# Cross-attention with the key projection one iteration earlier, key packs in two DMA queues, sums normalised in pieces and maxima ahead of scores

## The chip, the cores and the metric

The kernel runs on one core of one Trainium2 chip (trn2). The metric is the device time of one execution in microseconds, the median of three runs. Engines: TensorE (PE in the profile, its weight load PEld), VectorE (DVE), ScalarE (ACT), GpSimd (POOL) and SyncE (SP), which only issues DMAs.

## What is computed

Thirty-two samples of 100 tokens with 128 channels pass through four transformer layers, conditioned on a context of 1444 tokens per sample. Layers 0 and 1 hold self-attention, cross-attention and an MLP, layer 2 an attention with a mixture of experts, layer 3 a cross-attention. The change touches the three cross-attentions, which are this (16 heads of width 8):

```python
def mha(q, k, v):
    B, Nq, C = q.shape
    d = C // H
    qh = q.reshape(B, Nq, H, d)
    kh = k.reshape(B, k.shape[1], H, d)
    vh = v.reshape(B, v.shape[1], H, d)
    scores = jnp.einsum('bqhd,bkhd->bhqk', qh, kh) / jnp.sqrt(jnp.asarray(d, q.dtype))
    attn = jax.nn.softmax(scores, axis=-1)
    out = jnp.einsum('bhqk,bkhd->bqhd', attn, vh)
    return out.reshape(B, Nq, C)
```

k and v are the context times a 128x128 weight each. In layers 1 and 3 the context is layer-normalised first, in layer 3 also modulated by a scale and a bias per sample.

## The kernel before

`build` runs sixteen stages one after the other. `cross_attend` (L733) is one of them three times: cross0, cross1 and cross3, the last two with `normed=True`. In it every engine has a program of its own, and semaphores order them. `run` (L833) calls the engine's `period` once for each iteration b, from -3 to 32, with the middle of them in a hardware loop of three bodies. An iteration holds work for four samples: maxima of sample b+1, scores and values of sample b (and the rest of b-1), preparation of sample b+2, loading of b+3. It has NU = 24 steps u, a step being one chunk of 128 keys and one half of the heads, and the table of constants at L756 to L762 says in which step something else stands between.

The names, with their lines:

- **Loading.** GpSimd's queue loads the context of sample b+3: `load_tokens` (L908) in cross1 and cross3, `load_channels` (L915) in cross0, 704 KB and 64 KB each.
- **Normalising** (cross1, cross3): `statistics` (L1162) on VectorE in steps 11 to 20, `normalise` (L921) on GpSimd.
- **Projecting** on TensorE: `turn` (L1015) transposes the tokens in steps 3 to 5, `project_k` (L1023) in 6 to 8 (cross0: 3 to 5), `project_v` (L1032) in 11 to 13. ScalarE evicts each: `channels`, `keys`, `values_in` (L1099 to L1132).
- **Splitting.** `split` (L497) on GpSimd takes the fp32 keys and queries apart into three bf16 parts each: cast, subtract, cast, subtract. It waits until the packs of the sample before have landed (L944).
- **Packing.** DMAs put the parts into `kx` and `qx`, with the six products (`TERMS`) of parts side by side in the partitions so that one bf16 matmul sums them. SyncE issues them (L878 to L890): per sample two zero fills, twelve q transfers and twelve key packs `cross_k_packed<-cross_k_part` of 192 KB, each with 8 destination partitions of 8 runs. They wait for all of the sample's splits and for `score_ps`, since the scores of sample b-1 still read the buffer up to step 7.
- **Maxima** (L996): eight bf16 matmuls a step, reduced by VectorE at L1193 into `bmax`. The first of an iteration waits for the sample's packs (L998). After the last step L1185 reduces over the chunks, TensorE transposes (`turn_maxima`, step 1), VectorE makes the shift, and SyncE brings it into two rows of `qx` (L867 to L873).
- **Scores** (L1040): eight matmuls a step from step 8 on (`LATE`), over a ring of three PSUM banks that the projections share (`bank_empty`, L971); ScalarE exponentiates at L1140, `values` (L1055) multiplies by v in pairs of steps and sums in one bank.
- **Finishing**: `finish` (L515) divides the sums in step 10 on VectorE.

In a step TensorE's order is: a projection where there is one, then scores, then maxima, then values in every second step.

## Time and profile before

| what | value |
|---|---|
| median of three runs | 7940.8 us (7931.66 to 7952.67) |
| the profiled execution | 7947.68 us, its span 7946.0 us |
| TensorE busy | 4707.8 us (59%) |
| VectorE busy | 3911.6 us (49%) |
| ScalarE busy | 3066.9 us (39%) |
| GpSimd busy | 2071.1 us (26%) |
| mean granted clock of TensorE | 0.747 of 2.4 GHz |

The span goes from the first to the last instruction of the profiled execution; all sums of durations refer to it. A list of waits names who waited, for what, how long in total, how often, and the longest. A timeline row gives the start, how long, the engine, the line and operation, and in brackets the engine's idle time before it and what ended it. Time in the windows is counted from the span's start.

### The profile page before, as it was taken

What the parts mean: (1) busy time and instruction counts of PE and PEld (TensorE: products, weight loads), DVE (VectorE), ACT (ScalarE), POOL (GpSimd) and SP (SyncE); (2) the same over time, 40 slices, a digit from 0 to 9 for tenths busy, and PEclk for the clock granted to TensorE, in tenths of its full rate; (3) what the DMA queues carried; (4) which work ended last, traced back from release to release, by engine and by line L of the source; (5) the groups of instructions that cost most, each with busy time, mean ns of one, the idle gap of its engine ahead of it and who ended that gap; (6) DMA issues with size and microseconds to landing.
All of it is one profiled execution on the core that took longest, in us unless ns stands there. A gap on an engine that the chain in (4) does not pass through costs nothing. (4 is left out here: it accounts for less than half of the span.)

```text
span 7946.0 us, 181852 instructions
## 1 busy us (share of the span) xinstructions
PE 4707.8 (59%) x65296; PEld 2908.4 (37%) x65296; DVE 3911.6 (49%) x7508; ACT 3066.9 (39%) x6506; POOL 2071.1 (26%) x2487
## 2 busy tenths in 40 slices
PE   3644566666655453666566565566674566666666
PEld 2322333333332231343343342245552333334333
DVE  2644555555532453565565563222223565566554
ACT  1212455544432111454454453233211455455443
POOL 1112222222200204444444430000003344344440
PEclk6556888888866555888888886677776788888887
DMA  1203333333200102333333330033101333333331
GB/s 28 39 6 67 69 67 66 67 67 68 65 14 1 36 17 43 64 60 66 64 61 65 65 58 11 4 101 97 49 0 28 62 66 61 62 66 61 65 65 23
DMA packets 328430, 406.33 MB, mean 51 GB/s; under 512 B 164916, under 2 KB 232372, under 8 KB 327448
## 3 DMA queue, kind: packets, MB, share of 16 engines
q1 hardware_dynamic: 307736, 320.46, 20.2%
q0 software_dynamic: 19968, 75.51, 3.8%
q8 instruction: 538, 8.81, 0.5%
q14 instruction: 188, 1.54, 0.1%
HBM read 131.28 MB, written 2.25 MB: 17 GB/s over the span
## 5 line engine op out<-in xcount | busy, mean ns | idle before, releaser
L1193 DVE TRANSPOSE_TENSOR_REDUCE cross_block_max<-cross_psum 128x25 f32<-128x800 f32 x2304 | 2292.3, 1007 | 2113.3 <-PE cross_psum L1006 2096.4
L1140 ACT ACTIVATE cross_prob<-cross_psum 128x400 f32<-128x400 f32 x4608 | 2064.5, 501 | 2043.0 <-PE cross_psum L1050 1918.2
L1006 PE MATMUL cross_psum<-cross_q_packed,cross_k_packed 64*128 64x100 bf16 x18432 | 877.6, 219 | 1371.2 <-DMA cross_k_packed<-cross_k_part 1256.1
L1062 PE MATMUL cross_psum<-cross_prob,cross_v_and_ones 128*32 128x200 f32 x18432 | 1150.6, 371 | 87.8 <-issue 46.6
L1050 PE MATMUL cross_psum<-cross_q_packed,cross_k_packed 64*128 64x100 bf16 x18432 | 883.2, 219 | 496.6 <-ACT cross_prob L1140 318.8
L1006 PEld LDWEIGHTS cross_psum<-cross_q_packed,cross_k_packed 64*128 64x128 bf16 x18432 | 583.8, 102 | 1449.7 <-issue 1044.5
L1050 PEld LDWEIGHTS cross_psum<-cross_q_packed,cross_k_packed 64*128 64x128 bf16 x18432 | 515.4, 100 | 1242.2 <-ACT cross_prob L1140 833.0
L1062 PEld LDWEIGHTS cross_psum<-cross_prob,cross_v_and_ones 128*32 128x32 f32 x18432 | 517.8, 117 | 334.0 <-issue 102.5
L1029 PE MATMUL cross_psum<-cross_ctx_channels,cross_w 128*128 128x512 f32 x576 | 362.8, 715 | 72.3 <-ACT cross_k_rest L1115 41.0
L499 POOL CAST cross_q_part<-q_channels 128x100 bf16 (+1 forms) x96 | 25.6, 266 | 1374.5 <-DMA cross_k_packed<-cross_k_part 1374.5
L1037 PE MATMUL cross_psum<-cross_w,cross_ctx_channels 128*128 128x128 f32 x2304 | 338.5, 291 | 27.3 <-ACT cross_v_and_ones L1119 27.3
L495 POOL TENSOR_TENSOR cross_k_part<-cross_k_rest,cross_k_part 128x512 bf16<-128x512 f32 x288 | 333.1, 1157 | 53.1 <-POOL cross_k_part L494 53.1
L500 POOL TENSOR_TENSOR cross_k_rest<-cross_k_rest,cross_k_part 128x512 f32<-128x512 f32 x288 | 333.1, 1157 | 52.2 <-POOL cross_k_part L499 52.2
L924 POOL TENSOR_TENSOR cross_rstd<-cross_var_eps,cross_minus_half 128x12 f32<-128x12 f32 x64 | 147.1, 2298 | 734.8 <-DVE cross_var_eps L1177 734.5
L1115 ACT ACTIVATE cross_k_rest<-cross_psum,bias_columns 128x512 f32<-128x512 f32 x288 | 197.9, 687 | 346.6 <-PE cross_psum L1029 316.4
L1037 PEld LDWEIGHTS cross_psum<-cross_w,cross_ctx_channels 128*128 128x128 f32 x2304 | 284.2, 194 | 82.8 <-ACT cross_v_and_ones L1119 43.2
L695 ACT ACTIVATE self_prob<-self_psum 100x800 f32<-100x800 f32 x128 | 105.4, 836 | 457.8 <-PE self_psum L666 457.8
L1335 PE MATMUL attend_psum<-attend_prob_turned,attend_ctx_tokens 121*128 121x100 f32 (+1 forms) x768 | 170.7, 420 | 157.6 <-DMA attend_ctx_tokens<-in_ctx_n 157.6
L1119 ACT ACTIVATE cross_v_and_ones<-cross_psum 128x512 f32<-128x512 f32 (+1 forms) x288 | 163.8, 569 | 240.7 <-PE cross_psum L1037 240.7
L499 POOL CAST cross_k_part<-cross_k_rest 128x512 bf16<-128x512 f32 x288 | 175.5, 609 | 274.7 <-ACT cross_k_rest L1115 243.4
L245 POOL MEMSET pre_ln_minus_half<- 100x4 f32 x4 | 0.4, 102 | 905.4 <-POOLq L130 905.4
L1335 PEld LDWEIGHTS attend_psum<-attend_prob_turned,attend_ctx_tokens 121*128 121x128 f32 (+1 forms) x768 | 163.0, 325 | 162.9 <-issue 157.5
(212 smaller groups left out, 5894.3 us busy)
## 6 DMA issues: line engine op xcount, KB each, us to landing
cross_k_packed<-cross_k_part SPq DMA_DIRECT2D x1152, 192.0 KB
cross_ctx_tokens<-in_ctx_n POOLq DMA_DIRECT2D x64, 704.0 KB, 5.5
attend_ctx_channels<-in_ctx_t SPq DMA_DIRECT2D x32, 722.0 KB
cross_ctx_channels<-in_ctx_t POOLq DMA_DIRECT2D x32, 704.0 KB, 6.0
attend_ctx_tokens<-in_ctx_n SPq DMA_DIRECT2D x32, 665.5 KB
cross_q_packed<-cross_q_part SPq DMA_DIRECT2D x1152, 12.5 KB
self_q_packed<-self_q_part SPq DMA_DIRECT2D x192, 50.0 KB
self_k_packed<-self_k_part SPq DMA_DIRECT2D x192, 50.0 KB
```

What stands on the lines that cost most here:

```text
L495: link(pool.tensor_tensor(parts[2], rest, parts[1], ALU.subtract))
L499: link(pool.tensor_copy(parts[0], value))
L500: link(pool.tensor_tensor(rest, value, parts[0], ALU.subtract))
L1006: mm = pe.matmul(flat[:, o:o + TOK], kx[rn][rows, pr, k0:k0 + P], qx[rn][rows, pr, :], start=True, stop=True, tile_position=(a * SLOT, 0))
L1029: pe.matmul(ps[:, bank_of("K", u, t, r), :], W[:, 0:P], xt[:, t * TBLK:(t + 1) * TBLK], start=True, stop=True).then_inc(k_ps, 1)
L1037: mm = pe.matmul(ps[:, bank, c * P:(c + 1) * P], xt[:, k0:k0 + P], W[:, P:2 * P], start=True, stop=True)
L1050: mm = pe.matmul(ps[:, bank_of("S", u, a, r), i // 2 * TOK:(i // 2 + 1) * TOK], kx[rs][rows, pr, k0:k0 + P], qx[rs][rows, pr, :], start=Tr ...
L1062: mm = pe.matmul(ps[32 * j:32 * j + 32, SUM, half_ * 2 * TOK:(half_ + 1) * 2 * TOK], v[rv][:, c0:c0 + 32], prob[:, k % PROBS, :, j * TOK:( ...
L1115: act.activation(krest[:, t * TBLK:(t + 1) * TBLK], ps[:, bank_of("K", u, t, r), :], ACT.Identity, bias=col(bk)).then_inc(k_ready, 1)
L1140: act.activation(prob[:, k % PROBS, a, :], ps[:, bank_of("S", u, a, r), 0:GT], ACT.Exp, scale=ISQ).then_inc(prob_ready, 1)
L1193: dve.tensor_reduce(bmax[:, u, :], flat[:, base:base + 2 * GT].rearrange("p (k i) -> p k i", i=32), AX.X, ALU.max, apply_transpose=True).t ...
L1335: mm = pe.matmul(ps[:, 6, 0:TOK], xn[0:rows_of[c], c, :], probT[0:rows_of[c], c, :], start=(c == 0), stop=(c == CHUNKS - 1))
```

## The change

Six things change in `cross_attend`.

1. Transposes and key projection are of sample b+3 now, not of b+2: `T_AT` is steps 18 to 20 and `K_AT` 21 to 23 in all three stages; `project_v` stays at b+2. Statistics stand in steps 2 to 11 and serve the same iteration's normalising. Loads are of b+4 (tokens) and b+3 (channels), and one more iteration leads in.
2. Context loads are issued by SyncE, behind its packs.
3. GpSimd splits keys before queries, and in another order: the first cast of all three key blocks, then the second part, then the third.
4. SyncE issues the key packs of terms 0 and 1 (four DMAs) as soon as the first casts are done, then the q transfers. GpSimd issues terms 2 to 5 (eight DMAs) itself, behind its splits, with a semaphore `rest_in`.
5. `finish_part` spreads the division over steps 10 to 14.
6. In a step TensorE does maxima first, then scores.

```diff
@@ cross_attend: constants
-            NPACK = (2 + 2 * 2 * TERMS) * 16
+            NPACK = (2 + 2 * TERMS + 2 * 2) * 16
+            NREST = 2 * (TERMS - 2) * 16
+            loads_before, rest_before = nth * NB * NCTX, nth * NB * NREST
-            T_AT = (3, 4, 5) if normed else ()
-            K_AT = (6, 7, 8) if normed else (3, 4, 5)
+            T_AT = (18, 19, 20) if normed else ()
+            K_AT = (21, 22, 23)
             V_AT = (11, 12, 13)
-            FINISH_AT = LATE + 2
-            STATS_AT, AGGR_AT = 11, 17
+            FINISH_AT = range(LATE + 2, LATE + 7)
+            STATS_AT, AGGR_AT = 2, 8
+            SP_PACKS = (0, 1)
@@ SyncE
                                 sp.wait_ge(score_ps, at(b * NU))
+                                sp.wait_ge(kparts_ready, at(p * NKPART + 3))
+                                sp.sem_inc(passed, 1)
+                                for j in SP_PACKS:
+                                    for a in range(2):
+                                        sp.dma_start(kx[rp][slot_rows(a, j), :, :],
+                                                     kp[K_PART[j]][a * SLOT:(a + 1) * SLOT, :]).then_inc(packed_in, 16)
                                 sp.wait_ge(qparts_ready, at((p + 1) * NQPART))
...
-                                sp.wait_ge(kparts_ready, at((p + 1) * NKPART))
-                                sp.sem_inc(passed, 1)
-                                for a in range(2):
-                                    for j in range(TERMS):
-                                        sp.dma_start(kx[rp][slot_rows(a, j), :, :],
-                                                     kp[K_PART[j]][a * SLOT:(a + 1) * SLOT, :]).then_inc(packed_in, 16)
+                            if load and normed:
+                                load_tokens(b + 4)
+                            elif soon and not normed:
+                                load_channels(b + 3)
@@ GpSimd
                                 pool.wait_ge(packed_in, at(p * NPACK))
+                                pool.wait_ge(rest_in, rest_before + p * NREST)
...
+                                for t, k in enumerate(ks):
+                                    pool.wait_ge(k_ready, at(p * 3 + t + 1))
+                                    pool.sem_inc(passed, 1)
+                                    klink(pool.tensor_copy(kp[0][:, k], krest[:, k]))
+                                for k in ks:
+                                    klink(pool.tensor_tensor(krest[:, k], krest[:, k], kp[0][:, k], ALU.subtract))
+                                    klink(pool.tensor_copy(kp[1][:, k], krest[:, k]))
+                                for k in ks:
+                                    klink(pool.tensor_tensor(kp[2][:, k], krest[:, k], kp[1][:, k], ALU.subtract))
...
+                                pool.wait_ge(score_ps, at(b * NU))
+                                pool.sem_inc(passed, 1)
+                                for j in range(len(SP_PACKS), TERMS):
+                                    pack(j)
+                            if soon and normed:
                                 normalise(b + 3)
@@ TensorE
                                 if u == 0:
                                     pe.wait_ge(packed_in, at((n + 1) * NPACK))
+                                    pe.wait_ge(rest_in, rest_before + (n + 1) * NREST)
...
-                                if prep and u in T_AT:
+                                if soon and u in T_AT:
                                     turn(u, T_AT.index(u))
-                                if prep and u in K_AT:
+                                if soon and u in K_AT:
                                     project_k(u, K_AT.index(u))
...
+                                if nxt:
+                                    maxima(u)
                                 if exists("S", u, b):
                                     scores(u)
-                                if nxt:
-                                    maxima(u)
```

On TensorE, in the last steps of cross0's loop body now and in steps 3 and 4 before, the neighbourhood of a key projection (L1029 before, L1070 now), of scores (L1050, now L1091) and maxima (L1006, now L1047). Before:

```order
L1029 MATMUL cross_psum<-cross_ctx_channels,cross_w 128x512
L982 ISA
L982 REGISTER_ALU
L1050 MATMUL cross_psum<-cross_q_packed,cross_k_packed 128x100 x8
L999 REGISTER_ALU
L1006 MATMUL cross_psum<-cross_q_packed,cross_k_packed 128x100 x8
L1059 ISA
```

The change:

```order
L1070 MATMUL cross_psum<-cross_ctx_channels,cross_w 128x512
L1040 REGISTER_ALU
L1047 MATMUL cross_psum<-cross_q_packed,cross_k_packed 128x100 x8
L1022 ISA
L1022 REGISTER_ALU
L1091 MATMUL cross_psum<-cross_q_packed,cross_k_packed 128x100 x8
L1100 REGISTER_ALU
```

The maxima stand before the scores, and their wait for VectorE (L1040, L999 before) is now ahead of the scores' waits for ScalarE.

On SyncE, one iteration of cross0's loop body before:

```order
L867 DMA cross_shift_flat<-cross_shift_parts 50x2x32
L868 ISA
L872 DMA cross_q_packed<-cross_shift_flat 2x400 x4
L876 ISA
L877 ISA
L880 DMA cross_q_packed<-cross_zeros 2x800 x2
L883 DMA cross_q_packed<-cross_q_part 8x8x100 x12
L885 ISA
L889 DMA cross_k_packed<-cross_k_part 8x8x1536 x12
```

The change:

```order
L911 DMA cross_q_packed<-cross_shift_flat 2x400 x4
L915 ISA
L916 ISA
L920 DMA cross_k_packed<-cross_k_part 8x8x1536 x4
L922 ISA
L924 DMA cross_q_packed<-cross_zeros 2x800 x2
L927 DMA cross_q_packed<-cross_q_part 8x8x100 x12
L895 ISA
L897 ISA
L897 DMA cross_ctx_channels<-in_ctx_t 128x1408
L898 ISA
L898 DMA cross_ctx_channels<-in_ctx_t 128x128
```

Four key packs stand ahead of the q transfers, the other eight are gone from this queue, and the channel load stands behind everything.

On GpSimd in cross1's loop body, between the last key split and the normalising, the change (L981 is `pack`; the "ISA" ahead of it is the wait for the scores of sample b-1):

```order
L992 TENSOR_TENSOR cross_k_part<-cross_k_rest,cross_k_part 128x512
L153 REGISTER_ALU
L500 ISA
L500 COPY cross_q_part<-q_channels 128x100
L153 ISA
L501 TENSOR_TENSOR cross_q_rest<-q_channels,cross_q_part 128x100
L153 REGISTER_ALU
L495 CAST cross_q_part<-cross_q_rest 128x100
L153 REGISTER_ALU
L496 TENSOR_TENSOR cross_q_part<-cross_q_rest,cross_q_part 128x100
L998 ISA
L981 DMA cross_k_packed<-cross_k_part 8x8x1536 x8
```

The queries come last of the splits and eight packs follow them; before, no pack stood on this engine and the token load stood between the two splits.

## Rows read from the trace of the kernel before

**Rows 1.** The page: busy time, share and instructions.
```profile
PE 4707.8 (59%) x65296; PEld 2908.4 (37%) x65296; DVE 3911.6 (49%) x7508; ACT 3066.9 (39%) x6506; POOL 2071.1 (26%) x2487
```

**Rows 2.** The list of waits: who, for what, us in total, times, longest us.
```profile
POOL cross_q_part L499 <- DMA cross_k_packed<-cross_k_part: 1374.5, 92, 31.3
PE cross_psum L1006 <- DMA cross_k_packed<-cross_k_part: 1256.1, 95, 32.5
...
PEld cross_psum L1006 <- DMA cross_k_packed<-cross_k_part: 277.9, 15, 32.7
```

**Rows 3.** Line L1185 in each stage: duration min/median/max in ns, first and last start.
```profile
L1185 DVE TENSOR_REDUCE cross_chunk_max<-cross_block_max x32: 1212/1220/1228, 662.3 to 2243.0; 128x50 f32<-128x600 f32 x32
...
L1185 DVE TENSOR_REDUCE cross_chunk_max<-cross_block_max x32: 1212/1232/1250, 3143.8 to 4817.0; 128x50 f32<-128x600 f32 x32
...
L1185 DVE TENSOR_REDUCE cross_chunk_max<-cross_block_max x32: 1218/1231/1250, 6164.9 to 7840.0; 128x50 f32<-128x600 f32 x32
```

**Rows 4.** Windows: busy us by engine, granted clock, DMA share, GB/s; cross0, then cross1.
```profile
1198.20:1200.60 2.40, 2.39 (x37) 1.60 (x41) 1.67 (x2) 0.90 (x2) 1.28 (x4) 0.50 0.00 0
1198.20:1232.60 34.40, 30.41 (x607) 19.24 (x607) 27.59 (x35) 24.00 (x53) 12.96 (x18) 0.94 0.26 56
1232.60:1247.50 14.90, 0.00 (x0) 0.00 (x0) 1.18 (x1) 0.90 (x2) 0.00 (x0) 0.63 0.42 99
...
3921.30:3959.90 38.60, 33.28 (x619) 20.87 (x619) 30.49 (x60) 25.54 (x57) 16.12 (x20) 0.94 0.28 54
```

**Rows 5.** Timeline of two periods of cross0: packs, TensorE, GpSimd, q transfers.
```profile
1219.79 8.57 SPq L889 DMA_DIRECT2D cross_k_packed<-cross_k_part  x12
...
1247.51 0.52 PE L1006 MATMUL cross_psum<-cross_q_packed,cross_k_packed 64*128 64x100 bf16 x8 [14.95 <-DMA cross_k_packed<-cross_k_part]
1247.64 0.27 POOL L499 CAST cross_q_part<-q_channels 128x100 bf16 x1 [26.08 <-DMA cross_k_packed<-cross_k_part]
...
1249.08 0.38 POOL L495 TENSOR_TENSOR cross_q_part<-cross_q_rest,cross_q_part 128x100 bf16<-128x100 f32 x1 [0.18 <-POOL cross_q_part L494]
1254.38 0.61 POOL L499 CAST cross_k_part<-cross_k_rest 128x512 bf16<-128x512 f32 x1 [4.93 <-ACT cross_k_rest L1115]
...
1256.49 0.61 POOL L494 CAST cross_k_part<-cross_k_rest 128x512 bf16<-128x512 f32 x1 [0.17 <-POOL cross_k_rest L500]
...
1261.88 8.51 SPq L883 DMA_DIRECT2D cross_q_packed<-cross_q_part  x12
```

**Rows 6.** GpSimd's timeline (issues, normalising), then DMA issues: KB each, us to landing.
```profile
1220.42 0.55 POOL L918 DMA_DIRECT2D cross_ctx_channels<-in_ctx_t  x1 [3.32 <-PE cross_psum L1037]
...
3930.46 1.16 POOL L911 DMA_DIRECT2D cross_ctx_tokens<-in_ctx_n  x1 [7.18 <-PE cross_psum L1020]
...
3898.87 2.30 POOL L924 TENSOR_TENSOR cross_rstd<-cross_var_eps,cross_minus_half 128x12 f32<-128x12 f32 x1 [11.34 <-DVE cross_var_eps L1177]
...
3901.74 1.04 POOL L932 TENSOR_TENSOR cross_ctx_tokens<-cross_ctx_tokens,cross_rstd 128x512 f32<-128x512 f32 x1 [0.18 <-POOL cross_mean_rstd L927]
...
cross_ctx_channels<-in_ctx_t POOLq DMA_DIRECT2D x32, 704.0 KB, 6.0
...
cross_ctx_channels<-in_ctx_t POOLq DMA_DIRECT2D x32, 64.0 KB, 10.4
```

**Rows 7.** TensorE's timeline at a period's start in cross0, low clock.
```profile
1199.84 1.56 PE L1062 MATMUL cross_psum<-cross_prob,cross_v_and_ones 128*32 128x200 f32 x16
...
1202.11 1.26 PE L1029 MATMUL cross_psum<-cross_ctx_channels,cross_w 128*128 128x512 f32 x2
...
1208.83 0.35 PE L1050 MATMUL cross_psum<-cross_q_packed,cross_k_packed 64*128 64x100 bf16 x8
```

**Rows 8.** The same later in the period: two plain steps, full clock.
```profile
1224.10 0.35 PE L1050 MATMUL cross_psum<-cross_q_packed,cross_k_packed 64*128 64x100 bf16 x8 [0.42 <-ACT cross_prob L1140]
...
1224.57 0.88 PE L1062 MATMUL cross_psum<-cross_prob,cross_v_and_ones 128*32 128x200 f32 x16
...
1226.34 0.35 PE L1050 MATMUL cross_psum<-cross_q_packed,cross_k_packed 64*128 64x100 bf16 x8 [0.42 <-ACT cross_prob L1140]
```

More of the change, by code:

```diff
@@ L513, in build, with finish_part @@
         NFIN = 6
+        def finish_part(dve, link, o_read, bank, sel, den, b, bv, part):
+            half = bank[:, 0:NHALF * 2 * TOK].rearrange("p (u a q) -> p u a q", u=NHALF, a=2)
+            if part == 0:
+                link(dve.tensor_scalar(sel[:, :, :], half[:, :, 0, :], mask[:, 0:1], None, ALU.mult))
+                link(dve.scalar_tensor_tensor(sel[:, :, :], half[:, :, 1, :], mask[:, 1:2], sel[:, :, :], ALU.mult, ALU.add))
+                dve.sem_inc(o_read, 1)
+            elif part == 1:
+                link(dve.stream_shuffle(den[:, :, :], sel[:, :, :], DEN_ROWS))
+            elif part == 2:
+                link(dve.reciprocal(den[:, :, :], den[:, :, :]))
+            elif part == 3:
+                link(dve.tensor_tensor(sel[:, :, :], sel[:, :, :], den[:, :, :], ALU.mult))
+            else:
+                c0 = COLS[bv][0]
+                link(dve.tensor_tensor(AT[:, :, bass.ds(b * TOK, TOK)], sel[:, :, :],
+                                       C[:, c0:c0 + NHALF].rearrange("p (u o) -> p u o", o=1).to_broadcast([P, NHALF, TOK]), ALU.add))
         def finish(dve, link, o_read, bank, sel, den, b, bv):
@@ L830, in exists @@
                         return 0 <= (b if u >= LATE else b - 1) < NB
[L831 removed]
+                    return 0 <= b < NB if kind == "turn" else -2 <= b < NB - 2 if kind == "V" else -3 <= b < NB - 3
                 def run(body):
[L835 removed]
+                    for b in range(-4, 1):
                         body(b, b % 3)
[L837 removed]
+                    loops = (NB - 5) // 3
                     with body.eng.Fori(0, loops) as i:
@@ L938, in normalise, with period @@
                                                    ALU.subtract).then_inc(xn_ready, 1)
-                        def period(b, r, prev, now, nxt, prep, load):
+                        def period(b, r, prev, now, nxt, prep, soon, load):
                             p = b + 2
@@ L948, in period @@
                                 assert qlink.n == NQPART
-                            if load and normed:
-                                load_tokens(b + 3)
-                            if prep:
-                                klink = Chain(pool, kparts_ready, p, NKPART, own=True)
-                                for t in range(3):
-                                    k = slice(t * TBLK, (t + 1) * TBLK)
-                                    pool.wait_ge(k_ready, at(p * 3 + t + 1))
-                                    pool.sem_inc(passed, 1)
-                                    split(pool, klink, krest[:, k], [part[:, k] for part in kp], krest[:, k])
-                                assert klink.n == NKPART
-                            if load and normed:
+                                pool.wait_ge(score_ps, at(b * NU))
[3 more added lines that the diff above has]
+                            if soon and normed:
                                 normalise(b + 3)
-                            elif load:
-                                load_channels(b + 3)
                         run(Body(pool, period))
@@ L1177, in statistics, with period @@
                                 dve.tensor_scalar(ve[:, :], mv[:, :, 1], eps, None, ALU.add).then_inc(var_ready, 1)
-                        def period(b, r, prev, now, nxt, prep, load):
+                        def period(b, r, prev, now, nxt, prep, soon, load):
                             n = b + 1
```

97 lines of the change are left out of this document (52 added, 45 removed).

## The prediction

> **What bounds the kernel now.** I read the busy shares first: no engine is full, TensorE leads with 59% [rows 1]. So waits set the time, and the list of waits is the next view. TensorE waits 1256.1 us for the packed keys' transfers before a maxima group, in 95 waits, and 277.9 us more are booked on its weight load for the same reason; GpSimd waits 1374.5 us for the same transfers [rows 2]. One such wait per sample, 96 samples, (1256.1 + 277.9) / 96 = 16.0 us each. VectorE's and ScalarE's longer lists are TensorE's stall passed on.
>
> The three cross stages are periodic. The chunk maximum of L1185 runs once a sample, and its first and last starts give the period over 31 intervals [rows 3]: (2243.0 - 662.3)/31 = 51.0 us in cross0, (4817.0 - 3143.8)/31 = 54.0 in cross1, (7840.0 - 6164.9)/31 = 54.0 in cross3. Together that is 4929 us, most of the kernel.
>
> Inside a period [rows 4]: the engines work 34.4 us in cross0 and 38.6 in cross1, and then, in cross0, TensorE does nothing for 14.9 while DMA is busy on 42% of the sixteen engines. The work part starts at a granted clock of 0.50, that is 1.2 GHz, after the idle stretch, and is at 1.00 (2.4 GHz) later. The loop that makes the wait is visible in the instructions [rows 5]: the landing of the last key pack (1247.5) releases both the next maxima on TensorE and GpSimd; GpSimd splits q, waits for the key projection and its eviction (1254.38), and needs 3 x (2.11 + 2.11) = 12.7 for the key split, until 1267.1 or so; SyncE, busy with q transfers until 1270.4, then issues the twelve key packs. In the period before they were issued from 1219.79 and had landed at 1247.51, 27.7 us later. Projection, split, q transfers' remainder and packs in series fill the period: 6.9 + 12.7 + 3.3 + 27.7 = 50.6, against 51.0.
>
> **The change, part by part.** *Key projection a period earlier.* It removes from the loop the 6.9 us from the landing to the first key cast. GpSimd can start its casts when the former packs have landed; the last key block of its sample is evicted at the end of the period before, so I count from there (time 0 is the period's first maxima). The split costs, in [rows 5], 2.11 from a cast to the next cast with a subtraction between; a cast with the 0.17 behind it is 0.79, so a subtraction 1.32: after the third block's first cast 0.8 + 3 x (1.32 + 0.79) + 3 x 1.32 = 11.1, and the q split 1247.64 to 1249.46 = 1.8, with its last wait 2.0. GpSimd is free at 13.1.
>
> *Packs.* SyncE may issue its four when score unit 23 is done, in step 7, at about 10 to 11.5; 8.57/12 = 0.71 us each [rows 5], so until 13 to 14.4. GpSimd issues eight from 13.1. The trace has no key pack from GpSimd; the nearest rows are its loads, 0.55 to 1.16 us of issue each [rows 6]. Bounds: eight in 4.8 to 9.6 us; I take 4.8, since a pack has few long runs as L918 has. Transfer: twelve packs are 12 x 0.1966 = 2.36 MB; at the 99 GB/s of cross0's idle stretch 24 us [rows 4], and issue to landing was 27.7 in all. If the two queues only share what one gets, the packs land at 11.5 + 27.7 = 39; if they add, the slower half sets it, eight of twelve: 11.5 + 8 x 2.3 = 30, or 28 from a start at 10.
> The DMA share of 0.42 while only packs move, tail included [rows 4], says that one queue's packs keep about half of the engines busy, so there is room. The Trainium skill ("DMA: Bandwidth & Descriptors", on how many engines a DMA uses) says that the count divides the slowest dimension of both sides, 8 here, always the lowest eight for SyncE's queue and, for GpSimd's, eight from a rotating place. By it, half of GpSimd's packs would use the idle half and all land by 30, which leaves the sum below as it is; without it, at 39, the sum would be the first rival's. The share agrees for SyncE's packs, and no row shows GpSimd's.
>
> *What then ends the period.* Without the wait the work part remains: on average 51.0 - 16.0 = 35.0 in cross0 (the period shown has 34.4). The cold start goes: at 1.2 GHz each group of maxima or scores takes 0.17 to 0.20 more, the value group 0.68 more [rows 5, 7] than at 2.4 GHz [rows 8]; five groups and one make 1.6, and I take 1.5. What comes instead: the chunk maximum (1.22 to 1.23 [rows 3]) used to run in the wait and now stands between two steps' reduces, each step being 1.12 long [rows 8]; part of it shows, I take 0.5, between 0 and 1.2. 34.0 for cross0. For cross1 and cross3, where statistics now stand in steps 2 to 10 right behind it and VectorE leads until step 11, I add 1.4 instead: 38.6 - 1.5 + 1.4 = 38.5.
> *Maxima ahead of scores.* Same instructions, same steps: in plain steps the cycle is 2.23 us for two [rows 8], of which scores wait 0.42 for ScalarE, and the maxima already fit into that wait. Nothing. If VectorE is late, scores now stand behind the maxima; the two-deep buffers cover it.
> *Sums in pieces.* The same VectorE work in five steps instead of one; it falls beside the value projections of steps 11 to 13 in both forms, which lengthen TensorE's steps like the key projections do. 0 to 0.5 gained; I take 0. Without that cover VectorE would hold the maxima up.
> *The channel load of cross0 moves to SyncE,* behind four key packs and fourteen q transfers. q parts ready 13.1, then 14 x 0.71 = 9.9 of issue [rows 5] to 23.0, the second load's issue at 23.7, and landing 6.0 after that when alone, 10.4 beside packs [rows 6]: 30 to 34. Three projection steps take 1202.11 to 1208.83 cold start included [rows 7], 6.6, so step 21 is due at 34.0 - 6.6 = 27.4, before the load. With a landing at 30 the period is 36.5; with the late one, 34, it is 40.6.
> *Normalising in cross1 and cross3* starts behind GpSimd's packs: 13.1 + 4.8 = 17.9, then 2.9 and three pairs of 2.1 [rows 6]: 22.9, 25.0, 27.1. The transposes need them in steps 18, 19, 20, at about 26.5, 28.3 and 30.1. Covered with 3 us to spare. The token load follows the third transpose, at 31, and lands after 6.0 as the channels do, 3 to 4 us before the statistics of the next period's step 2.
> *One more leading iteration* adds no new link to the start of a stage; bounded by -10 and +10 us a stage, taken as 0.
>
> **Sum**: cross0 31 x (51.0 - 36.5) = 450; cross1 31 x (54.0 - 38.5) = 480; cross3 the same, 480; total 1410. The profiled execution took 7947.7 us, span 7946.0, so 6538; the three runs' median is 7 us under it, and I say 6535. Its own range, with packs' issue at 1.16 and the boundary at 0 or 2 us a period, is 6440 to 6660.
>
> **Rivals.** *The queues don't add.* All packs use the same engines, and twelve of them take the 27.7 us of [rows 5] whoever issues them. The Trainium skill, same page, section on issuing engines, says that DMAs from several issuers run on the same sixteen engines and that a second issuer saves only issue time. Against: the half-empty share of [rows 4]. Then packs land at 39, the token load cuts into them, cross1 and cross3 take about 41, and cross0's load lands late, 40.6: 31 x (10.4 + 13.0 + 13.0) = 1128 gained, 6813. Chance 0.18.
> *GpSimd becomes the chain in cross1 and cross3*: each pack's issue costs 1.16 or more, the third normalised block comes at 32, transposes wait 2 us, period 40.5: 62 x 2 = 124 us less gain, 6660. Inside the upper edge; 0.08.
> *More is gained*: the load in cross0 lands in time and the pieces of the sums and the earlier maxima take 1.5 us off every period: 31 x (51.0 - 33.5) + 62 x (54.0 - 36.8) = 1609, 6332; 0.08.
> *Slower than before*: GpSimd's queue moves a key pack far slower. Eight must land between 13 and 54, so it decides at 5 us a pack, 39 GB/s, against 2.3 us now (27.7/12). With two engines at work for a pack instead of eight, 8 us a pack, the period is 13 + 64 + 1 = 78: 31 x (27 + 24 + 24) = 2325 slower, 10266. For: no row shows such a pack. Against: GpSimd's loads of 704 KB land in 6.0 us beside SyncE's packs. 0.04.
> *It does nothing*: GpSimd is still gated by the landing of the former packs, and if the split were not shortened the loop would be 13 + 1 + 27.7 + 9 as before. The casts would have to wait for the projection in their own period; the order above shows it in the one before. 0.02.
>
> **Numbers.** Forecast 0.60. The range reaches from 6400, half of the better case, to 6850, over the shared queues; outside are the slow case, the null and some of the best case. One measurement can tell 0.3%, 24 us, from no change: faster 0.94, within 0.02, slower 0.04.
>
> **What would show it.** The wait of TensorE for key packs should fall from 16.0 us a sample to under 1; in cross0 instead a wait of a projection for the channel load of 1 to 3 us; L1185's starts 36.5, 38.5 and 38.5 apart; granted clock near 1.00 throughout the stages; DMA share above 0.6 while both queues pack. Landings of packs at 39 with the wait still there would show shared engines; a wait of a transpose for L965's data (now L936) would show GpSimd as the chain; key packs of over 5 us each would make all of it wrong.

## The result, and the profile after

The changed kernel took 7420.9 us (median of four runs, 7406.2 to 7440.3) against 7946.2 for the kernel before, run beside it: a ratio of 0.934, 95% interval 0.932 to 0.937. It is faster by 525 us, where 1410 were forecast, and lies far outside the range. The profiled execution took 7406.2 us, span 7404.4.

The page, busy time and, in forty slices, the granted clock; then three groups of instructions:

```profile
PE 4757.1 (64%) x65296; PEld 2934.4 (40%) x65296; DVE 3894.5 (53%) x7508; ACT 3077.4 (42%) x6506; POOL 2364.9 (32%) x3063
...
PEclk6556888888886555588888997667686688888988
...
L1047 PE MATMUL cross_psum<-cross_q_packed,cross_k_packed 64*128 64x100 bf16 x18432 | 882.4, 219 | 344.1 <-issue 202.5
L1070 PE MATMUL cross_psum<-cross_ctx_channels,cross_w 128*128 128x512 f32 x576 | 385.0, 755 | 296.2 <-DMA cross_ctx_channels<-in_ctx_t 225.5
L981 POOL DMA_DIRECT2D cross_k_packed<-cross_k_part x768 | 432.7, 570 | 174.8 <-issue 83.1
```

The work is the same as in [rows 1] (65,296 matmuls), and TensorE no longer waits for packed keys: L1047 is the L1006 of [rows 2]. But the clock stands at 8 tenths in most of the cross stages' slices (a digit is a slice of 185 us; cross0 holds the 5th to the 12th, cross1 the 18th to the 24th, cross3 the last eight), and "issue", time in which the engine waited for nothing that the profile shows, now leads before the maxima.

The chunk maximum (L1185, now L1226) in the three stages, duration in ns, then first and last start, to be held against [rows 3]:

```profile
L1226 DVE TENSOR_REDUCE cross_chunk_max<-cross_block_max x32: 1217/1229/1250, 686.0 to 2195.9; 128x50 f32<-128x600 f32 x32
...
L1226 DVE TENSOR_REDUCE cross_chunk_max<-cross_block_max x32: 1215/1228/1255, 3103.5 to 4514.2; 128x50 f32<-128x600 f32 x32
...
L1226 DVE TENSOR_REDUCE cross_chunk_max<-cross_block_max x32: 1215/1231/1254, 5863.5 to 7306.4; 128x50 f32<-128x600 f32 x32
```

Over 31 intervals the periods are 48.7, 45.5 and 46.5 us (51.0, 54.0, 54.0 before; 36.5, 38.5, 38.5 forecast). The windows of these stretches (length, busy us by engine, granted clock, DMA share, GB/s):

```profile
686.00:2195.90 1509.90, 1016.50 (x18621) 619.14 (x18625) 871.29 (x1080) 762.83 (x1678) 489.55 (x718) 0.84 0.48 68
3103.50:4514.20 1410.70, 1028.94 (x18969) 644.26 (x18973) 980.65 (x1805) 805.14 (x1765) 743.75 (x950) 0.90 0.50 72
5863.50:7306.40 1442.90, 1037.09 (x18969) 649.38 (x18973) 976.32 (x1804) 820.04 (x1766) 744.08 (x949) 0.89 0.48 70
```

**What the packs' window looks like.** One iteration of cross0, timeline; its first maxima stand at 1184.40:

```profile
1194.98 4.95 SPq L920 DMA_DIRECT2D cross_k_packed<-cross_k_part  x4
1195.40 4.46 POOL L981 DMA_DIRECT2D cross_k_packed<-cross_k_part  x8 [1.70 <-PE cross_psum L1091]
1200.07 2.49 SPq L924 DMA_DIRECT2D cross_q_packed<-cross_zeros  x2
1202.61 12.40 SPq L927 DMA_DIRECT2D cross_q_packed<-cross_q_part  x12
1215.37 0.37 SPq L897 DMA_DIRECT2D cross_ctx_channels<-in_ctx_t  x1
...
1224.62 2.08 PE L1070 MATMUL cross_psum<-cross_ctx_channels,cross_w 128*128 128x512 f32 x2 [3.29 <-DMA cross_ctx_channels<-in_ctx_t]
...
1227.59 0.61 POOL L987 CAST cross_k_part<-cross_k_rest 128x512 bf16<-128x512 f32 x1 [27.73 <-ACT cross_k_rest L1156]
```

The q transfers, 0.71 us each in [rows 5], take 1.03 here; over the stage the median of an iteration is 1.11 each, against 0.66 in the kernel before. The channel load's two parts go out 31.0 and 31.5 us after the maxima (forecast: the second at 23.7), and the projection starts at 40.2. GpSimd's next casts follow right behind it. So in cross0 the load, the projection, the split and the q transfers are links of one loop: the next load goes out at 1261.68, 46.3 us after this one. GpSimd's own packs land up to 21.9 us after their issue:

```profile
L981 POOL DMA_DIRECT2D cross_k_packed<-cross_k_part x8: 562/562/578, 1195.4 to 1199.3; - x8
...
DMA to landing us min/median/max: 6.5/13.0/21.9
```

So the last lands at about 1221, 26 to 27 us after the first issue; the median from the first issue to the last pack's end is 26 us in each stage, and 28 in the kernel before. The DMA view of this window, 1195 to 1222, by queue:

```profile
DMA packets 1971, 3.10 MB, mean 115 GB/s; under 512 B 1300, under 2 KB 1368, under 8 KB 1968
## 3 DMA queue, kind: packets, MB, share of 16 engines
q0 software_dynamic: 640, 1.58, 49.0%
q1 hardware_dynamic: 1328, 1.48, 36.1%
```

And the same of the kernel before, 1220 to 1247, where SyncE's queue held the packs and GpSimd's the channel load:

```profile
DMA packets 1114, 3.19 MB, mean 118 GB/s; under 512 B 200, under 2 KB 200, under 8 KB 1112
## 3 DMA queue, kind: packets, MB, share of 16 engines
q1 hardware_dynamic: 936, 2.37, 38.7%
q0 software_dynamic: 176, 0.79, 13.1%
```

The packets' time is 85% of the window instead of 52%, and the rate is the same, 115 against 118 GB/s. In cross0 mostly 8 packets were under way at once before, and now 8 or 16; for moments there are up to 27, more than there are engines, so that a share of packet time is no measure of what room is left. What the Trainium skill says of where GpSimd's transfers go ("DMA: Bandwidth & Descriptors", section "Why a DMA increments its semaphore by 16 and not by 1"), to engines from a rotating place instead of always the lowest, fits the share, which rose; the rate did not rise with it. The Trainium skill's section "Issuing engines are not separate DMA queues" on the same page says that several issuers run on the same sixteen engines, and the rate agrees. What held the rate there no run shows.

**The stall nobody forecast.** TensorE in cross1, start, length, [idle before]:

```profile
3920.24 0.35 PE L1047 MATMUL cross_psum<-cross_q_packed,cross_k_packed 64*128 64x100 bf16 x8
3928.08 0.52 PE L1091 MATMUL cross_psum<-cross_q_packed,cross_k_packed 64*128 64x100 bf16 x8 [7.48 <-issue]
```

The DMA view for the first 3.5 us of that gap, 3920.6 to 3924.1 (a share counts the packets that start in the window with their whole time, so it can pass 100%):

```profile
q0 software_dynamic: 162, 0.41, 103.9%
q1 hardware_dynamic: 18, 0.01, 2.2%
```

and for the rest, 3924.1 to 3928.0:

```profile
q0 software_dynamic: 112, 0.30, 57.1%
q1 hardware_dynamic: 97, 0.02, 6.8%
q8 instruction: 1, 0.02, 3.5%
```

One packet of the instruction queue, 16 KB, starts 3.5 us into the gap, takes 2.19 us, and TensorE goes on 1.8 us later, with groups of 0.52 us instead of 0.35: the granted clock, 1.00 before the gap, is 0.50 behind it. I merged TensorE's matmul and weight-load records between the first and last chunk maximum of each stage and listed every gap of over 1 us for which the profile names no cause, the unexplained gaps from here on: 62, 37 and 42 of them. In 116 of these 141 such a packet was under way, and in 21 more one had ended at most 1 us before the gap; of the 93 gaps of over 3 us, 92 hold one, where gaps placed at other times would hold one in 60%. The median gap ends 1.7 us behind the packet's end. They sum to 6.9, 5.3 and 6.1 us a period.

The records do not say for which engine such a packet is. There are 17 in a loop of three iterations, at nearly the same places of TensorE's program each time, and in that loop TensorE has some 4000 instructions and weight loads of the profile, all other engines together under 1100; so I take them for TensorE's program, fetched as it runs.

### The profile page after: what moved, and what is told of

Read it like the earlier page. It is cut to its first block and busy times, and to the rows that moved or that the text cites. A ratio compares the mean times of both kernels' runs of the same rounds, so it can differ in the third digit from the quotient of the medians.

```text
span 7404.4 us, 182234 instructions
## 1 busy us (share of the span) xinstructions
PE 4757.1 (64%) x65296; PEld 2934.4 (40%) x65296; DVE 3894.5 (53%) x7508; ACT 3077.4 (42%) x6506; POOL 2364.9 (32%) x3063
## 5 line engine op out<-in xcount | busy, mean ns | idle before, releaser
L1091 PE MATMUL cross_psum<-cross_q_packed,cross_k_packed 64*128 64x100 bf16 x18432 | 872.1, 217 | 389.8 <-ACT cross_prob L1181 205.9
L1047 PE MATMUL cross_psum<-cross_q_packed,cross_k_packed 64*128 64x100 bf16 x18432 | 882.4, 219 | 344.1 <-issue 202.5
L1047 PEld LDWEIGHTS cross_psum<-cross_q_packed,cross_k_packed 64*128 64x128 bf16 x18432 | 526.7, 100 | 1019.4 <-issue 590.9
L1091 PEld LDWEIGHTS cross_psum<-cross_q_packed,cross_k_packed 64*128 64x128 bf16 x18432 | 567.1, 100 | 522.6 <-ACT cross_prob L1181 341.8
L1070 PE MATMUL cross_psum<-cross_ctx_channels,cross_w 128*128 128x512 f32 x576 | 385.0, 755 | 296.2 <-DMA cross_ctx_channels<-in_ctx_t 225.5
L981 POOL DMA_DIRECT2D cross_k_packed<-cross_k_part x768 | 432.7, 570 | 174.8 <-issue 83.1
L1078 PE MATMUL cross_psum<-cross_w,cross_ctx_channels 128*128 128x128 f32 x2304 | 360.4, 303 | 58.3 <-issue 33.5
L1078 PEld LDWEIGHTS cross_psum<-cross_w,cross_ctx_channels 128*128 128x128 f32 x2304 | 302.5, 204 | 117.1 <-issue 68.5
L1061 PE MATMUL cross_psum<-constants,cross_ctx_tokens 128*128 128x128 f32 x768 | 161.2, 346 | 204.5 <-POOL cross_ctx_tokens L965 177.2
L1070 PEld LDWEIGHTS cross_psum<-cross_ctx_channels,cross_w 128*128 128x128 f32 x576 | 100.1, 218 | 380.5 <-issue 137.4
## 6 DMA issues: line engine op xcount, KB each, us to landing
cross_k_packed<-cross_k_part POOLq DMA_DIRECT2D x768, 192.0 KB, 12.5
cross_q_packed<-cross_q_part SPq DMA_DIRECT2D x1152, 12.5 KB
```

What stands on the lines that cost most here:

```text
L981: pool.dma_start(kx[(r + 2) % 3][slot_rows(a, j), :, :], kp[K_PART[j]][a * SLOT:(a + 1) * SLOT, :]).then_inc(rest_in, 16)
L1047: mm = pe.matmul(flat[:, o:o + TOK], kx[rn][rows, pr, k0:k0 + P], qx[rn][rows, pr, :], start=True, stop=True, tile_position=(a * SLOT, 0))
L1070: pe.matmul(ps[:, bank_of("K", u, t, r), :], W[:, 0:P], xt[:, t * TBLK:(t + 1) * TBLK], start=True, stop=True).then_inc(k_ps, 1)
L1078: mm = pe.matmul(ps[:, bank, c * P:(c + 1) * P], xt[:, k0:k0 + P], W[:, P:2 * P], start=True, stop=True)
L1091: mm = pe.matmul(ps[:, bank_of("S", u, a, r), i // 2 * TOK:(i // 2 + 1) * TOK], kx[rs][rows, pr, k0:k0 + P], qx[rs][rows, pr, :], start=Tr ...
```

## The experiments

Times are medians beside runs of the kernel before (7938 to 7949 us in all sessions); the changed kernel's ratio is 0.934. A period is the time from one sample's chunk maximum to the next one's, worked out as above.

| run | us | ratio, 95% interval | periods cross0/1/3 |
|---|---|---|---|
| changed kernel | 7420.9 | 0.934, 0.932 to 0.937 | 48.7 / 45.5 / 46.5 |
| e1 one queue, load from ScalarE | 7548.1 | 0.951, 0.950 to 0.953 | 45.9 / 49.2 / 49.3 |
| e2 packs of 64 columns | 6576.4 | 0.828, 0.826 to 0.830 | 35.7 / 38.9 / 39.4 |
| e3 load from ScalarE | 7378.1 | 0.928, 0.926 to 0.931 | 47.7 / 45.9 / 46.5 |
| e4 projection not ahead | 7559.5 | 0.952, 0.950 to 0.954 | 45.9 / 50.2 / 49.9 |
| e5 scores first | 7480.5 | 0.942, 0.940 to 0.944 | 49.0 / 46.9 / 46.3 |
| e6 sums at once | 7444.7 | 0.937, 0.935 to 0.939 | 48.9 / 46.4 / 46.5 |
| e7 cross0 not ahead | 7310.5 | 0.920, 0.918 to 0.923 | 45.8 / 45.8 / 46.6 |
| e8 three channel buffers | 7231.6 | 0.911, 0.909 to 0.913 | 42.8 / 45.6 / 46.3 |
| e9 half packets | 7384.1 | 0.930, 0.929 to 0.932 | 48.4 / 45.2 / 45.9 |
| e10 = e8, projection sooner | 7219.5 | 0.909, 0.906 to 0.912 | 43.5 / 45.8 / 46.3 |
| e11 half the bytes | 6647.9 | 0.838, 0.837 to 0.840 | 36.6 / 39.6 / 40.4 |
| e12 = e8, one queue | 7586.2 | 0.956, 0.954 to 0.957 | 47.5 / 49.5 / 49.3 |
| e13 = e8, a pair at a time | 8381.5 | 1.055, 1.053 to 1.056 | 48.5 / 60.7 / 61.3 |
| e14 = e8, half packets | 7192.1 | 0.905, 0.903 to 0.906 | 43.3 / 45.1 / 45.5 |
| e15 = e8, six and six | 7199.5 | 0.906, 0.904 to 0.908 | 43.2 / 45.5 / 46.5 |
| e16 = e8, six and six, halves | 7046.0 | 0.887, 0.886 to 0.889 | 41.0 / 43.9 / 44.4 |

### Do the packs' bytes cost anything? (e2, e11)

```diff
-                                        sp.dma_start(kx[rp][slot_rows(a, j), :, :],
-                                                     kp[K_PART[j]][a * SLOT:(a + 1) * SLOT, :]).then_inc(packed_in, 16)
+                                        sp.dma_start(kx[rp][slot_rows(a, j), :, 0:64],
+                                                     kp[K_PART[j]][a * SLOT:(a + 1) * SLOT, 0:64]).then_inc(packed_in, 16)
```

GpSimd's packs are cut the same way, and e11 has 0:768 in place of 0:64. Both kernels leave out the rest of the packed keys, so that their output is not the program's.

> Leaves out most of the packed keys: each of the 12 key transfers moves 64 of the 1,536 columns, so that nearly no bytes are moved, while every wait, issue and instruction stays. Theory C (pack traffic holds up instruction fetches, query transfers and the channel load): TensorE's idle time that nothing explains falls from 5.3 to 7 us a period to under 3, the SyncE issues return from about 0.95 to 0.71 us each, the channel load of cross0 lands near 31 us instead of 39.6, periods near 37/38.5/38.5, time near 6570 us. Rival (TensorE's own work is longer than forecast, and the packs are hidden already in cross1 and cross3): periods near 41/41.5/42, time near 6900 us.

> Leaves out half of the packed keys: each of the 12 key transfers moves 768 of the 1,536 columns; all else as changed. The dose between the changed kernel (7421) and the run with 64 columns (6576). If the stall grows with the time that packs occupy the engines: about half of the loss remains, periods near 42/42/43, time near 7000 us. If only a backlog that lasts past a step matters (the packs now landing by 14 us after their start, ahead of the fetches and the query transfers): periods within 1.5 us of 35.7/38.9/39.4, time 6600 to 6750 us.

e2's windows of the three stages:

```profile
671.50:1776.90 1105.40, 907.05 (x18621) 573.18 (x18625) 866.56 (x1078) 759.18 (x1678) 488.24 (x717) 0.97 0.12 31
2690.60:3896.70 1206.10, 964.98 (x18969) 611.84 (x18973) 975.77 (x1804) 801.90 (x1765) 741.81 (x950) 0.97 0.12 28
5249.20:6469.10 1219.90, 963.21 (x18969) 611.94 (x18973) 974.78 (x1804) 817.48 (x1766) 743.06 (x950) 0.97 0.12 27
```

Same instructions, same waits, a twenty-fourth of the packs' bytes: 845 us less, and periods within 1 us of the forecast ones. Theory C held, and the q issues are back at a median of 0.66 us each. PE's busy time itself falls, by 109, 64 and 74 us a stage, with the clock at 0.97 instead of 0.84 to 0.90; long unexplained gaps go from 141 to 36, from 6.9/5.3/6.1 to 1.3/0.9/0.9 us a period. The rest stand at fixed places of every third iteration, the longest, 2.9 to 4.3 us, at one place that I take for the jump back of the loop of three. Of the 845 us, 773 are gone with half the bytes too, and only 72 remain (e11): of its two forecasts the second held, 6600 to 6750. The cost is not in proportion to the bytes. GpSimd's packs land in a median of 5 us there instead of 12.6. That the cost comes with the part of the traffic still under way when TensorE's fetches, the q transfers and the load are due fits this, and is not shown further. e11's packets are half as large as well, but halved packets with all the bytes bring little (e9, below).

### The channel load of cross0 (e3, e7, e8)

e3 issues it from ScalarE behind the third value eviction; e7 puts `K_AT` of cross0 back to steps 3 to 5 of its own iteration; e8 gives it three buffers and issues it first. SyncE's order in e8, its buffers and waits left out:

```diff
+                            if soon and not normed:
+                                load_channels(b + 3, r)
                             if prep:
...
-                            elif soon and not normed:
-                                load_channels(b + 3)
```

> Only cross0 changes: the channel load is issued by ScalarE behind the third value eviction, not by SyncE behind the query transfers. Theory D (cross0 is held by that load's late issue): it lands near 25 us of the period, the key projection no longer waits, cross0's period falls from 48.7 to about 43 or 44, time near 7265 us; cross1 and cross3 stay at 45.5 and 46.5. Rival (the load only takes turns with the packs on the same engines, so the packs and the queries come later by as much): cross0 within 1.5 us of 48.7, time within 45 us of 7421.

> In cross0 alone the key projection is back at steps 3 to 5 of the sample's own iteration; cross1 and cross3 stay as changed. In the run with no projection ahead cross0 took 1576 us against 1678 in the changed kernel. If the stages are independent, cross0's period is 45.9 here too and the time is 102 us below 7421, near 7319. Rival (that cross0 gained from something else in that run): time within 30 us of 7421.

> In cross0 the channels have three buffers, and SyncE issues the load of a sample at the start of the iteration, ahead of the key transfers, so that its 740 KB move while no packs are under way; the projection stays one iteration ahead. Theory (the load and the packs compete for the same engines in the second half of the period): no projection waits for the load any more, cross0's period falls from 48.7 to 43 or 44, time 7260 to 7290 us. Rival (instruction fetches behind the packs take over as the limit, as in cross1): 45.5 or more, 7320 us or more. Rival (the load was never what held cross0): within 30 us of 7421.

e3 gained 1.0 us a period in cross0: the rival was right, an earlier issue inside the pack window takes its share from the packs. There the load's first part lands in a median of 14.1 us instead of 6.9, the q issues take 1.43 us each instead of 1.11, and the packs end 2.7 us later after their first issue. e7 gained 110 us where 102 were reckoned: in cross0 the earlier projection *costs* 2.9 us a period. e8, which takes the same 768 KB out of the window, brings 5.9: 7232 us, below its forecast of 7260 to 7290. TensorE's wait for the load, 4.2 us a period, is gone, and with it the loop through the load. The other costs are not: the q issues have the same median, 1.11 us, and the unexplained gaps are still 6.4 us a period.

### The second queue (e1, e12, e13, e15)

e1 and e12 put all twelve packs on SyncE (four, the q transfers, eight), and the first four wait for all splits there, where the changed kernel's go after the first casts; e13 lets GpSimd wait for each two packs before the next two:

```diff
                                 for j in range(len(SP_PACKS), TERMS):
+                                    if j > len(SP_PACKS):
+                                        pool.wait_ge(rest_in, rest_before + p * NREST + 32 * (j - len(SP_PACKS)))
+                                        pool.sem_inc(passed, 1)
                                     pack(j)
```

> All 12 key transfers of a sample on SyncE (four, the 14 query transfers, then eight), as in the kernel before, with the key projection still one iteration ahead. The channel load of cross0 is issued by ScalarE, as in the run that moves only that load; so this run is read against that one. Theory A (the packing is limited by something both queues share): the packs still take about 27 us, start 2 to 3 us later because SyncE now waits for all parts, and the time is at most 100 to 250 us above the run with two queues. Theory B (each queue adds its own rate): the twelve packs need half as long again as with two queues, about 40 us, periods of 52 us and more in all three stages, over 400 us above.

> The kernel with three channel buffers, its twelve key transfers all on SyncE, so that the load of cross0 is out of the packs' way in both. With the load competing, cross0 took 45.9 us a period with one queue and 47.7 with two. Theory (that came from the load, which gets a half of an engine that it shares with one queue and a third of one that it shares with two): with the load out of the way cross0 is slower with one queue, by 2 to 3 us as cross1 and cross3 are: 45 to 46 against 42.8, time 7500 to 7550 us. Rival (one queue is simply better in cross0, for instance since the fetches wait less): cross0 at 42.8 or below, time at most 7430 us.

> On the kernel with three channel buffers (7232): GpSimd issues its eight key transfers two at a time and waits for the landing of each two before the next, so that its queue never holds more than 384 KB. If TensorE's fetches are late because of the backlog that the queues have taken up: the unexplained idle time of 6.8/5.9/6.5 us a period halves in all three stages; the packs gain or lose little, time 7050 to 7180 us. If they are late because the engines are full while any two queues pack: no change of that idle time, and the gaps between the pairs lengthen the packs by 3 waits of 1 to 2 us: time 7250 to 7400 us.

Beside a competing load one queue is better in cross0 (45.9 against 47.7) and worse elsewhere; with the load out of the way (e12 against e8) it is worse everywhere, by 4.7, 3.9 and 3.0 us, 355 in all; in cross0 2 to 3 were forecast, and 7500 to 7550 us. What the second queue brings is not rate: with it twelve packs take 26 us, and in the kernel before, all in one queue, 28. In e12 the eight packs stand behind the q transfers, the twelve take 33 to 35 us (medians of the stages), and TensorE waits for them as in the kernel before:

```profile
1218.21 0.52 PE L1043 MATMUL cross_psum<-cross_q_packed,cross_k_packed 64*128 64x100 bf16 x8 [13.03 <-DMA cross_k_packed<-cross_k_part]
1266.03 0.52 PE L1043 MATMUL cross_psum<-cross_q_packed,cross_k_packed 64*128 64x100 bf16 x8 [12.67 <-DMA cross_k_packed<-cross_k_part]
```

Issued from 1231.37, landed by 1266: 34.7 us with the q transfers between, against 27 with two queues. The loop of [rows 5] is closed again: from the landing to the next packs' first issue, at 1279.18, are 13.2 us of split, and 13.2 + 34.7 = 47.9 stands against a period of 47.5. How much of the 355 us is the later start of the first four packs, which e12 changes as well, the runs do not separate. That e1 would lie 100 to 250 us over e3 held (170), and of theory A the shared rate held, not the 27 us. e13 came out 1150 us over e8, where at most 170 were forecast. GpSimd's timeline in cross0:

```profile
1243.26 1.12 POOL L986 DMA_DIRECT2D cross_k_packed<-cross_k_part  x2 [10.67 <-DMA cross_k_packed<-cross_k_part]
1250.36 1.12 POOL L986 DMA_DIRECT2D cross_k_packed<-cross_k_part  x2 [5.98 <-DMA cross_k_packed<-cross_k_part]
1257.13 1.12 POOL L986 DMA_DIRECT2D cross_k_packed<-cross_k_part  x2 [5.64 <-DMA cross_k_packed<-cross_k_part]
```

Two packs with nothing behind them take 5.6 to 6 us from the end of their issue to the landing, nearly 7 with it, so four rounds need 27 where the queue as it was ran them together with SyncE's. And in cross1 and cross3 GpSimd sits in those waits with the normalising behind them, for which TensorE then waits: 17 us a period in merged records, put down to the tokens:

```profile
PE cross_psum L1069 <- POOL cross_ctx_tokens L970: 1339.6, 99, 45.6
```

The unexplained idle time there, gaps under 1 us included, fell from 5.8/6.4 to 3.9/4.2 us a period. That is a third, but it does not show the backlog as the cause: a fetch that comes late inside the 17 us of waiting costs nothing and is not counted.

### Is it the projection? (e4)

All edits of the projection's place are undone (`T_AT`, `K_AT`, `STATS_AT`, `AGGR_AT`, samples b+2); both queues stay.

> The projection goes back to where it was, in the iteration of the sample's split, with its statistics and loads; both queues, the pieces of the sums and the order of maxima and scores stay. If all the gain comes from the projection's place: periods near 51/54/54 and a time of 7850 to 7950 us. If the second queue brings a part of it: periods 2 to 4 us shorter, 7600 to 7750 us.

Better than either forecast: 139 us of the 525 need the projection ahead. Each half alone, with the smaller edits in both, gives 380 to 392 (e1 7548, e4 7560), and together they give 525 to 560, the higher with the load as in e1 (e3): in cross0 the projection even takes 2.9 back (e7), in cross1 and cross3 it brings 4.7 and 3.4.

### The order in a step, and the sums (e5, e6)

> Only the order within a step goes back: scores, then maxima. Theory (the order is worth nothing, since TensorE is held by the pack window and not by a step's tail): time within 30 us of the changed kernel's 7421, periods within 0.5 us of 48.7/45.5/46.5. Rival (maxima ahead give VectorE its reduction earlier and take away TensorE's waits for it): periods 1 to 2 us longer, 7500 to 7600 us.

> Only the sums go back to one step: all six VectorE instructions at step 10 (in cross1 and cross3 behind that step's statistics). Theory (VectorE has slack there): time within 30 us of 7421. Rival (the six instructions, about 3 us, hold up the block maxima and with them TensorE once a period): periods 1 to 2 us longer in all stages, 7500 to 7600 us.

Scores first costs 60 us, and the intervals don't touch: maxima ahead is worth 0.8%, in cross1 most of it. Neither expectation had it. TensorE's waits for ScalarE grow there from 3.8 to 5.7 us a period; they grow as much in cross3, from 4.0 to 5.8, whose period does not get longer, so they do not show the cause, which stays open. The sums at once are 24 us slower with overlapping intervals: not told apart from nothing.

### Packets, and the best version (e9, e10, e14, e15, e16)

```diff
+                                        for h in range(2):
+                                            c = slice(h * KW // 2, (h + 1) * KW // 2)
+                                            pool.dma_start(kx[(r + 2) % 3][slot_rows(a, j), :, c],
+                                                           kp[K_PART[j]][a * SLOT:(a + 1) * SLOT, c]).then_inc(rest_in, 16)
```

> GpSimd's eight key transfers are cut into halves of 768 columns: the same bytes in 16 issues with packets of half the size; all else as changed. Theory C1 (TensorE's instruction fetches wait behind large packets already taken up by the DMA engines, 6,144 B at 0.84 us each): TensorE's unexplained idle time falls from 7.2/5.7/6.7 us a period by a third or more, time 7200 to 7350 us. Theory C2 (the fetch waits for a share of engines that are full, whatever the packet): no change of that idle time; GpSimd issues for 9 us instead of 4.5, and the smaller packets may cost the packs a little more, time 7420 to 7550 us.

> Candidate for the best version: three channel buffers in cross0, six key transfers on each queue, GpSimd's six in halves (12 issues, about 7 us instead of 9). The halves alone took the unexplained idle time of cross1 and cross3 from 5.9/6.5 to 4.0/4.1 us a period but added 1.6 us of waiting for GpSimd's tokens; six and six took that wait away. If both add: 7150 to 7180 us. If the bytes in the window are the limit and the rest is shifted about: 7190 to 7220 us, as each alone.

e9's 7384 us lie between its two forecasts. With halves the unexplained idle time falls by 1.5 and 2.5 us in cross1 and cross3, and not in cross0; GpSimd's longer issuing gives 1.4 and 1.6 back as a wait for tokens, in which a late fetch can hide, so that the packet's size is not shown as the cause. Of the steps on top of e8, the projection sooner (e10) changed nothing that can be told; halves (e14) gained 39 us, as forecast (37), and six packs on each queue (`SP_PACKS = (0, 1, 2)`, e15) 32, where at most 30 or over 50 were forecast; both together (e16) gained 186: more than their sum, and more than I expected (7046 us against 7150 to 7180). The unexplained gaps fell with it in cross0 too, from 6.4 to 5.0 us a period. Why they do more than add is open. e16 is 375 us faster than the changed kernel and 903 faster than the one before. Three token buffers in cross1 and cross3, the counterpart of e8, were not tried.

## Why the prediction was wrong, step by step

The step that failed is a term put at nothing without a reason: "What then ends the period" takes over the work part of 34.0 and 38.5 us as if nothing moved beside it. With the packs moving beside it the period is 13.0, 6.6 and 7.1 us longer than the same instructions and waits take without their bytes (e2). The other steps:

- **What is left without the packs' wait**: 34.0, with the load 36.5, in cross0 and 38.5 in the others. e2 shows 35.7, 38.9 and 39.4: right, for a kernel without pack traffic. The way there had an error: the 16.0 us of wait added TensorE's two lists of [rows 2], which hold partly the same stalls. Merged, the gaps before the maxima were 14.1, 12.5 and 12.0 us a period, so what remained was 36.9, 41.5 and 42.0, and that held stalls behind fetches which the period shown in [rows 4] happened not to have.
- **Packs beside the work cost nothing.** Never written down as a term, and the one that failed. It costs 13.0, 6.6 and 7.1 us a period (changed kernel less e2): unexplained gaps 5.6, 4.4 and 5.2, slower instructions at a lower clock 3.5, 2.1 and 2.4, and in cross0 4.2 of waiting for the load. In sum (13.0 + 6.6 + 7.1) x 31 = 828 us.
- **Landing at 30 if the queues add.** They don't: the packs landed 37 us after the first maxima, 26 after their first issue, and the first rival had 39. The 0.42 of [rows 4] did not mean room: with packs in one queue 118 GB/s went with a share of 0.52, with packs in two 115 with 0.85. The rival gave 6813, though, since it had no price for the traffic beside the work either.
- **The channel load, 30 to 34.** It let the projection start at 40.2. The 14 q issues took 14.9 us instead of 9.9, so it went out at 31.0. Its landing was misread, too: 6.0 and 10.4 us in [rows 6] are the first and the second part of one load, both beside packs, and not the load alone and beside them. So the rows gave 34, and a period of 40.6, and the 36.5 of the sum had no row. In the changed kernel the two parts land in 6.9 and 10.2 us (medians), nearly as before; with next to no pack bytes (e2) in 3.8 and 4.0. In cross0 the load's lateness turned the moved projection into a loss (e7); out of the window nothing waits for the load (e8).
- **GpSimd** was right: eight packs issued in 4.46 us (4.8 taken), its tokens late by 0.7 us a period on average.
- **Maxima ahead: nothing.** It brought 60 us (e5). **Sums: 0** stands, within 24 us. **The leading iteration, -10 to +10 us a stage**: first chunk maximum 25.4, 10.7 and 11.2 us later after the stage's start; the end of a stage is 6 to 8 us shorter.
- **Clock near 1.00**: 0.84, 0.90, 0.89. Without the bytes (e2) it was 0.97 in all three.

The sum: 31 x (12.2 + 7.0 + 8.0) = 843 us from the periods, 27 from starts and ends: 870, against 7406 - 6538 = 868.

## What to carry to other kernels

When a wait for DMA goes away because the traffic now runs beside the work, price what else needs the engines in that window: instruction fetches, small transfers, loads. A run that keeps every wait and shortens the transfers gives that price at once. Then move what can move out of the window: the 768 KB load issued ahead of it brought 189 us (e8), and issued earlier inside it 43 (e3). A second queue brought no rate here; it let the packs pass the small transfers of the first.

## What the runs showed of the hardware

- The instruction queue moves 16 KB packets in the same stretches as the data queues; 17 of them go with a loop of three iterations. Beside packs such a packet starts up to 7.1 us into the standstill that it ends; half of these standstills last 2.5 to 5.3 us, the longest 10.3, and of 92 gaps over 3 us ahead of which TensorE ran at a granted clock of 1.00 (2.4 GHz), 76 are followed by 0.50 (1.2 GHz). The packets themselves take 1.3 us on the mean, against 1.1 in e2: it is their start that is late. One place of every third iteration costs 2.9 to 4.3 us even without the packs' bytes. That the fetch is late because of its place behind other queues' packets is argued from the runs, not seen: no record tells when it was asked for.
- With packs in two queues instead of one the share of packet time rose from 0.52 to 0.85 and the rate stayed, 118 and 115 GB/s: a 3,072 B packet of SyncE's took 0.25 us on the mean in the kernel before and 0.34 beside the second queue. Two such runs from GpSimd's queue are one packet of 6,144 B, with a mean of 0.76 us.
- SyncE's issue of a 12.5 KB transfer took 0.66 us (medians) in the kernel before, with all packs in SyncE's queue (e1, e12) and without the packs' bytes (e2), and 1.11 us where GpSimd's queue packed beside it (changed kernel, e8).
